# Graph layer: early maxima from the tenth sort level on, their one-hots on ScalarE, lane steps of the large sort between the small one's

**Trace summary.** How to read it: one execution, slowest core, us unless ns; L and a number is a source line. 1 busy time by engine, 2 the same in 40 slices (tenths; PEclk the granted TensorE clock), 3 DMA queues, 4 the chain that set the end, 5 groups by cost and what they waited for, 6 DMA issues and landing times. The chain is left out here.

```text
span 1333.8 us, 10382 instructions
## 1 busy us (share of the span) xinstructions
PE 340.1 (25%) x1872; PEld 227.0 (17%) x1872; DVE 847.1 (64%) x1936; ACT 155.4 (12%) x467; POOL 871.8 (65%) x906
## 2 busy tenths in 40 slices
PE   4861211110411122211221122112211221122486
PEld 3751101100300011101110111011101110011354
DVE  7999999999403545554555555554655555546586
ACT  3531100000100000000000000000000000000155
POOL 1027566551677777777777777777777777777572
PEclk9985555555555555555555555555555555555699
DMA  9433344443535666666666666666666666666355
GB/s 231 134 97 91 121 159 155 147 140 121 172 104 168 220 204 225 207 221 201 226 211 219 210 220 203 223 210 217 210 218 214 214 212 215 215 211 212 126 179 155
DMA packets 85707, 248.06 MB, mean 186 GB/s; under 512 B 19274, under 2 KB 27188, under 8 KB 85684
## 3 DMA queue, kind: packets, MB, share of 16 engines
q0 software_dynamic: 42592, 116.32, 31.1%
q1 hardware_dynamic: 42778, 131.09, 27.0%
q10 hardware_dynamic: 314, 0.40, 0.1%
HBM read 131.19 MB, written 116.55 MB: 186 GB/s over the span
## 5 line engine op out<-in xcount | busy, mean ns | idle before, releaser
L518 POOL DMA_INDIRECT ring<-h_rows,nbr_now x660 | 633.8, 960 | 201.0 <-issue 194.9
L1239 DVE SCALAR_TENSOR_TENSOR runmax<-runmax,same_now,ring 128x256 f32<-128x256 f32 x660 | 321.2, 487 | 412.8 <-DMA ring<-h_rows,nbr_now 395.5
L498 POOL DMA_INDIRECT ring<-h_rows,e_sorted x125 | 134.6, 1077 | 99.0 <-DVE runmax L1046 46.2
L678 PE MATMUL tp<-hot_i,hot_p 128*128 128x50 bf16 x660 | 35.5, 219 | 604.3 <-DVE hot_i L1216 604.3
L678 PEld LDWEIGHTS tp<-hot_i,hot_p 128*128 128x128 bf16 x660 | 29.5, 119 | 635.0 <-DVE hot_i L1216 635.0
L868 DVE TENSOR_TENSOR base<-base 128x256 f32<-128x256 f32 (+7 forms) x329 | 123.8, 376 | 6.2
L869 DVE TENSOR_TENSOR base<-base 128x256 f32<-128x256 f32 (+7 forms) x329 | 121.4, 369 | 0.0
L655 PE MATMUL mm_ps<-w_cat,xt 128*125 128x256 f32 x200 | 103.5, 672 | 23.0 <-ACT xt L565 23.0
L1214 DVE TENSOR_TENSOR hot_p<-bp,node_p 128x1920 bf16<-128x1920 f32 x44 | 94.7, 2153 | 6.4 <-issue 5.8
L565 ACT COPY xt<-xt_ps 128x250 f32<-128x250 f32 x150 | 55.2, 368 | 364.2 <-PE xt_ps L542 311.0
L507 POOL DMA_INDIRECT agg<-early_running_max,e_node_at x50 | 47.5, 950 | 49.4 <-DMA early_running_max<-runmax 34.4
(11 more groups left out here) (168 smaller groups left out, 479.5 us busy)
## 6 DMA issues: line engine op xcount, KB each, us to landing
running_max<-runmax SPq DMA_DIRECT2D x132, 512.0 KB
running_max<-runmax SPq DMA_DIRECT2D x44, 384.0 KB, 3.3
early_running_max<-runmax SPq DMA_DIRECT2D x25, 640.0 KB, 3.0
ring<-h_rows,nbr_now POOLq DMA_INDIRECT x660, 3.1
x_again<-in_x SPq DMA_DIRECT2D x50, 125.0 KB
agg<-in_x SPq DMA_DIRECT2D x10, 560.0 KB
h_rows<-runmax SPq DMA_DIRECT2D x10, 560.0 KB
out_y<-base SPq DMA_DIRECT2D x10, 560.0 KB
```

The costliest lines, as they stand in the source:

```text
L498: pool.indirect_dma_start(ring[:, r % E_SLOTS, :], None, h_dram[0:NODES, :], bass.IndirectOffsetOnAxis(ap=e_nbr[:, r:r + 1], axis=0)).then ...
L518: pool.indirect_dma_start(ring[:, h * HR + r, :], None, h_dram, bass.IndirectOffsetOnAxis(ap=nbr_now[:, h, r:r + 1], axis=0)).then_inc(s_r ...
L678: ins = pe.matmul(cnt_ps, hot_p[:, h, r, :], hot_i[:, h, r, :], start=False, stop=False, skip_group_check=True)
L1239: dve.scalar_tensor_tensor(out=runmax[:, slot, :], in0=runmax[:, slot - 1 if slot else 2 * HR - 1, :], scalar=same_now[:, h, r:r + 1], in1 ...
```

**Old kernel.**

| | before |
|---|---|
| time, median of 3 runs | 1337.89 us (1337.79 to 1338.86) |
| time of the profiled execution | 1335.72 us |
| its span in the profile | 1333.8 us |
| busy: PE, PEld | 340.1, 227.0 us |
| busy: DVE | 847.1 us |
| busy: ACT | 155.4 us |
| busy: POOL | 871.8 us |
| L518, POOL, 660 gathers of the large part | 633.8 us |
| L1239, DVE, their maxima | 321.2 us |
| L498, POOL, 125 gathers of the early part | 134.6 us |
| L1046, DVE, their maxima | 60.1 us |
| L507, POOL, 50 gathers of early results | 47.5 us |

**Computes.**

```python
# x (6250, 256) f32, src and dst (100000,) int32
neighbors = x[dst]
h = relu(neighbors @ fc_w + fc_b)
aggregated = maximum(segment_max(h, src, num_segments=6250), 0)
y = concat([x, aggregated], axis=1) @ weights_matrix
out = layernorm(x + y, axis=-1)          # no scale, no shift
```

**Change tried.** The constants move the start and the pace of the early maxima: they are now due from the iteration of the tenth sort level on, at 1.6 for each step, and are issued behind each half of a step instead of behind each run of steps. The one-hots of the early counts are made by ScalarE with 50 absolute distances and two long Relu operations for each 25 rounds, in place of two VectorE comparisons; they are counted one iteration later, and the row numbers are worked out ahead of the last iteration instead of the one before it. Lane steps of the large sort are put between steps of the small sort, and no longer only behind its turns. The bias rows are loaded earlier and split between GpSimd and ScalarE, with the first product waiting for them instead of the first transpose; the second load of x waits until the edges are there; the last stores of h and of the early maxima are made in two pieces.

```diff
 AHEAD = NT - 2 * BODIES
 LANE_TURNED = 1
 LANE_BACK = 2
-E_FIRST_STEPS = 8
-E_PER_STEP = 1.5
+LANE_EVERY = 3
+E_FIRST_STEPS = 4
+E_PER_STEP = 1.6
 MERGED_AHEAD = 3
...
-        E_COUNT_AFTER = list(range(E_ROUNDS // E_HOT))
+        E_HOT_AFTER = list(range(E_ROUNDS // E_HOT))
+        E_COUNT_AFTER = [n + 1 for n in E_HOT_AFTER]
+        E_DECODED = 13
         run_end = {LOGW: LOGW - 1}
...
             load_x(0)
             for part in PARTS:
                 sp.dma_start(src_in[part, E_COLS:EC], src_rows[part, E_COLS:EC]).then_inc(s_src, 16)
+            sp.wait_ge(s_src, 32)
+            sp.wait_ge(s_dst, 32)
             load_x(1)
...
-            pe.wait_ge(s_bias, len(BIAS_ROWS))
             h_turn(pe, 0)
             for k in range(E_LOG + 1, 2 * E_LOG + 1):
...
                         ins = pe.matmul(e_cnt_ps, e_hot_p[:, n, :], e_hot_i[:, n, :], start=(r == 0), stop=(r == E_ROUNDS - 1),
                                         skip_group_check=True)
                     ins.then_inc(s_e_hot_free, 1)
-                if k == LOGN - 1:
+                if k == LOGN:
                     pe.wait_ge(s_consts, 32)
...
                 act.copy(e_upper_half, e_back_ps[:, E_W // 2:E_W]).then_inc(s_e_up, 1)
                 h_evacuate(act, tiles_back(k))
             h_evacuate(act, range(E_LOG * TILES_A_LEVEL, NT))
+            def e_one_hots(c):
+
+                if c == 0:
+                    act.wait_ge(s_consts, 32)
+                    act.wait_ge(s_e_dec, E_DECODED)
+                else:
+                    act.wait_ge(s_e_hot_free, c)
+                for n in range(E_HOT):
+                    r = c * E_HOT + n
+                    act.activation(e_hot_p[:, n, :], cst[:, C_IOTA:C_IOTA + P], ACT.Abs, bias=e_minus_p[:, r:r + 1])
+                    ins = act.activation(e_hot_i[:, n, :], cst[:, C_IOTA:C_IOTA + NT], ACT.Abs, bias=e_minus_i[:, r:r + 1])
+                ins.then_inc(s_e_apart, 1)
+                act.wait_ge(s_e_apart, c + 1)
+                act.activation(e_hot_p, e_hot_p, ACT.Relu, bias=ones[:, 0:1], scale=-1.0)
+                act.activation(e_hot_i, e_hot_i, ACT.Relu, bias=ones[:, 0:1], scale=-1.0).then_inc(s_e_hot, 1)
+
             for k in range(LOGW + 1, LOGN + 1):
                 for n, h in enumerate((1, 0)):
 
...
                              pairs(tp[:, half(h)], 1 << (k - LOGW - 1))[1]).then_inc(s_up, 1)
                 act.wait_ge(s_tr, level_base(k, 5) + 3)
                 act.copy(upper_half, bp[:, half(1)]).then_inc(s_up, 1)
+                if k - LOGW - 1 in E_HOT_AFTER:
+                    e_one_hots(E_HOT_AFTER.index(k - LOGW - 1))
 
 
             def stage_neighbours(h, t):
...
                     lane_e = lane_k - 1
 
+            def fill(n):
+
+                for _ in range(n):
+                    if lane_k < LOGW - 1 or lane_k == LOGW - 1 and lane_e == lane_k - 1:
+                        lane_step()
+
             for k in range(E_LOG + 1, 2 * E_LOG + 1):
                 n = k - E_LOG
                 dve.wait_ge(s_e_up, 2 * n - 1)
@@ -955,8 +988,9 @@
                 e_exchange(pairs(e_fwd_ps, d)[0], e_upper.rearrange("p (a d) -> p a d", d=d), *pairs(e_keys[1 - now], d))
                 for e in range(n - 2, -1, -1):
                     e_apart(1 << e)
-                for _ in range(LANE_TURNED):
-                    lane_step()
+                    if e % LANE_EVERY == 1:
+                        fill(1)
+                fill(LANE_TURNED)
 
                 dve.wait_ge(s_e_up, 2 * n)
                 now = (e_steps - E_SETUP) % 2
@@ -965,15 +999,14 @@
                 e_exchange(e_back_ps[:, 0:E_W // 2], e_upper_half, out_low, out_high)
                 for e in range(E_LOG - 2, -1, -1):
                     e_apart(1 << e)
+                    if e % LANE_EVERY == 1:
+                        fill(1)
                 if k < 2 * E_LOG:
-                    for _ in range(LANE_BACK):
-                        lane_step()
+                    fill(LANE_BACK)
 
             assert e_steps == e_lane_end[2 * E_LOG]
 
-            while lane_k < LOGW - 1:
-                lane_step()
-            lane_step()
+            fill(LOGW * LOGW)
 
 
             def linked(semaphore, start=0):
...
             link(dve.tensor_scalar(e_node_t[:, :], e_node_f[:, :], 1.0 / NT, -(NT - 1) / (2.0 * NT), ALU.mult, ALU.add))
             link(dve.tensor_scalar(e_node_t[:, :], e_node_t[:, :], ROUNDER, None, ALU.add))
             link(dve.tensor_scalar(e_node_t[:, :], e_node_t[:, :], -ROUNDER, None, ALU.add))
-            link(dve.tensor_copy(e_node_p[:, :], e_node_t[:, :]))
-            link(dve.scalar_tensor_tensor(out=e_node_i[:, :], in0=e_node_t[:, :], scalar=float(-NT), in1=e_node_f[:, :],
-                                          op0=ALU.mult, op1=ALU.add))
-
-            dve.wait_ge(s_h, 2 + NT)
-            dve.wait_ge(s_consts, 32)
-            link(dve.tensor_copy(e_iota_ps, cst[:, C_IOTA:C_IOTA + P]))
-
-            def e_one_hots(c):
-                if c > 0:
-
-                    dve.wait_ge(s_e_hot_free, c)
-                rounds = slice(c * E_HOT, (c + 1) * E_HOT)
-                dve.tensor_tensor(e_hot_p, e_iota_ps.unsqueeze(1).to_broadcast([P, E_HOT, P]),
-                                  e_node_p[:, rounds].unsqueeze(2).to_broadcast([P, E_HOT, P]), ALU.is_equal)
-                dve.tensor_tensor(e_hot_i, e_iota_ps[:, 0:NT].unsqueeze(1).to_broadcast([P, E_HOT, NT]),
-                                  e_node_i[:, rounds].unsqueeze(2).to_broadcast([P, E_HOT, NT]), ALU.is_equal).then_inc(s_e_hot, 1)
+            link(dve.tensor_scalar(e_minus_p[:, :], e_node_t[:, :], -1.0, None, ALU.mult))
+            link(dve.scalar_tensor_tensor(out=e_minus_i[:, :], in0=e_node_t[:, :], scalar=float(NT), in1=e_node_f[:, :],
+                                          op0=ALU.mult, op1=ALU.subtract))
 
             e_round = 0
 
...
             e_due = -E_FIRST_STEPS * E_PER_STEP
             for k in range(LOGW, LOGN + 1):
                 if k > LOGW:
-                    if k - LOGW - 1 in E_COUNT_AFTER:
-                        e_one_hots(E_COUNT_AFTER.index(k - LOGW - 1))
-                    if k == LOGN - 1:
+                    if k == LOGN:
                         early_node_rows()
 
                     dve.wait_ge(s_up, level_base(k, 3) + 3)
@@ -1124,9 +1141,8 @@
                     for h in (1, 0):
                         for n in run:
                             half_step(k, h, n)
-                    if k > LOGW:
-                        e_due += E_PER_STEP * len(run)
-                        early_rounds(max(0, int(e_due) - e_round))
+                            e_due += E_PER_STEP / 2
+                            early_rounds(max(0, int(e_due) - e_round))
             early_rounds(E_ROUNDS)
```

More of the change, by code:

```diff
@@ L119, in build @@
         bias_next = sb("bias_next", [BIAS_K, D], BF16)
-        bias_last = sb("bias_last", [BIAS_K, D], BF16)
         bias_parts = sb("bias_parts", [BIAS_K, D], BF16)
@@ L145, in build @@
         e_node_t = sb("e_node_t", [P, E_ROUNDS], F32)
-        e_node_p = sb("e_node_p", [P, E_ROUNDS], BF16)
-        e_node_i = sb("e_node_i", [P, E_ROUNDS], BF16)
+        e_minus_p = sb("e_minus_p", [P, E_ROUNDS], F32)
+        e_minus_i = sb("e_minus_i", [P, E_ROUNDS], F32)
         e_last = sb("e_last", [P, 2], I32)
@@ L202, in build @@
         e_back_ps = bp[:, 0:P]
-        e_iota_ps = xt_ps[:, 0, 0:P]
         e_cnt_ps = mm_ps[:, 0, 0:NT]
@@ L229, in build @@
         s_e_hot = sem("early_onehots_ready")
+        s_e_apart = sem("early_distances_ready")
         s_e_hot_free = sem("early_onehots_free")
@@ L324, in e_turned_held @@
             return (e_turned_end[k] - E_SETUP) % 2
+        H_STORED = [32 * len(range(q, GROUPS, H_SETS)) + 32 * ((GROUPS - 1) % H_SETS == q) for q in range(H_SETS)]
+        E_STORED = [16 * len(range(q, E_ROUNDS // E_GROUP, E_SETS)) + 16 * ((E_ROUNDS // E_GROUP - 1) % E_SETS == q)
+                    for q in range(E_SETS)]
         E_HELD = e_lane_held(2 * E_LOG)
@@ L388, in _ @@
             for g in range(GROUPS):
-                sp.wait_ge(s_h, 2 + HG * (g + 1))
-                for part in PARTS:
-                    sp.dma_start(h_tiles[part, g * HG:(g + 1) * HG, :], hg[g % H_SETS][part, :, :]).then_inc(s_h_st[g % H_SETS], 16)
+                for a, e in ((0, 3), (3, HG)) if g == GROUPS - 1 else ((0, HG),):
+                    sp.wait_ge(s_h, 2 + HG * g + e)
+                    for part in PARTS:
+                        sp.dma_start(h_tiles[part, g * HG + a:g * HG + e, :], hg[g % H_SETS][part, a:e, :]).then_inc(s_h_st[g % H_SETS], 16)
             for g in range(E_ROUNDS // E_GROUP):
[L395 to L398, removed]
+                for a, e in ((0, 3), (3, E_GROUP)) if g == E_ROUNDS // E_GROUP - 1 else ((0, E_GROUP),):
+                    t0, slot = g * E_GROUP, g % E_SETS * E_GROUP
+                    sp.wait_ge(s_e_acc, t0 + e)
```

(31 more changed lines are left out.)

**After the run.** New time over old: 0.9892, so faster.

The changed kernel takes 1325.53 us (median of 5 runs, 1319.06 to 1327.65) against 1337.89 us before (5 runs, 1337.18 to 1340.48): ratio 0.9892, 95% interval 0.9863 to 0.9921. It is faster by 12.4 us, about a third of the 34 us that were forecast. Its runs also lie further apart than those of the kernel before; the profiled execution, 1319.06 us with a span of 1317.3 us, is the fastest of the five.

What follows compares the result with a forecast made beforehand. GpSimd's 660 late gathers bound the kernel, and VectorE's sort sets their start. Freeing 24.6 us, adding 6.4 us of maxima and smaller terms, moves the 50 gathers to 306.5 us, 34 us earlier: 1304 us, range 1293 to 1318.

Steps and rivals of the forecast that it cites:

- chain of 660 gathers: Late gathers GpSimd issues one after another from about 403 us; untouched by the change, so only the first issue, 403.4 us, counts.
- The 50 gathers of early results: Gathers of early rows on GpSimd, 62.7 us of work from 340.65 us; claimed to start at the last turn, 306.5 us.
- 24.6 us of one-hot comparisons: Early one-hots in the large sort, 17.4 + 7.2 us, claimed to be freed from VectorE and subtracted from the last turn's time.
- 19 us of one-hots per iteration: ScalarE's 50 small and two long operations per iteration: up to 23.4 us, brought near 19 by overlap.
- four waits of 2 us: VectorE needs ScalarE's result after some 17 us for the next turn; 2 us put down in each of four turns.
- The sum: Start of the 50 gathers: 316.66 - 24.6 + 6.4 = 298.5 us, less 2, plus ScalarE's turns and 2 for round trips: 306.5 us.
- Denser rounds waiting for their gathers: Part of the slower case: early rounds waiting for gathered rows, given no size of its own.
- the rival for the other side: ScalarE takes 28 us per iteration, five turns wait 10 us each, denser rounds wait for gathers: 1342 us; chance of slower 0.05.
- 2 us denser: At the kernel's beginning: a denser start claimed to bring the 50 gathers 2 us earlier.
- the forecast's other terms: Around the last turn: 6.4 us of maxima moved ahead, 2 us denser beginning, 2 us in each of four turns, 2 us round trips.

**Why the prediction was wrong.**

The forecast was 1304 us, 34 us less than before; the kernel took 1325.5, 12.4 us less. The forecast was right about what the time hangs on, the start of the gathers on GpSimd, and wrong in one assumption under its sum: that VectorE would never wait for the rows of the early part. It waited 34.2 us, mainly because the maxima now stand singly and slow the early gathers: with a wait behind each maximum the kernel took 1311.7 us, with the maxima in groups again 1306.8.

**Right: where the time is decided.** The forecast took the kernel's second part for a chain of 660 gathers, so that only the issue of the first one counts. It came 17.6 us earlier (403.4 to 385.8 us), and the profiled execution took 16.7 us less. The 50 gathers of early results start at the last turn of the large sort (where TensorE transposes it for the last time), because the early maxima and the row numbers are done by then, as forecast. The larger part of the gain comes from the 24.6 us of one-hot comparisons taken off VectorE: with them put back, and the rest left as changed, the kernel took 1333.8 us, so they are worth some 8 of the 12.4 us. What the earlier end of the maxima is worth alone was not run.

**Right: ScalarE is no obstacle.** The forecast was 19 us of one-hots per iteration and four waits of 2 us. In the profile an iteration's one-hots take 17.2 us (127.2 to 144.4 us): 388 and 323 ns long, the small operations overlap and a pair comes every 0.52 us. In the large sort VectorE waited for ScalarE once, 1.2 us, and that was at 126.35 us, ahead of the first one-hot. The Trainium skill (page "SBUF — State Buffer", section "Who interferes with whom") says ScalarE never waits on another engine for a port; the rows agree, as the one-hots keep a pitch of 0.51 to 0.54 us in all five iterations.

**Wrong: that VectorE alone sets the time of the last turn.** The sum subtracted VectorE's work, and took for granted that the early gathers, which before had waited 46.2 us for VectorE, would keep up. They did not. VectorE waited 34.2 us for gathered rows, and the turn came at 321.4 us instead of 306.5. "Denser rounds waiting for their gathers" was only named in the rival for the other side, without a price. The turn did not come 34 us late, because the sum left out a saving as well: single maxima also take away short stops of VectorE, 0.11 us each (the next operation starts 0.40 us after a single maximum, 0.51 us after one that another waits for). Between 113 us and the end of the early maxima there were about 126 of them before, and 29 up to the row numbers in the changed kernel, so some 11 us by estimate. With nothing for ScalarE instead of 8 us, 306.5 + 34.2 - 11 - 8 = 321.7 us, near the 321.4 measured. Two parts of the change made the gathers late:

- *The single maximum behind each half step.* Before, most maxima stood two to five in a row, each waiting for the one ahead of it, which left short gaps in VectorE's stream. Singly, between half steps, they leave none, and many gathers in such a stretch take 1.83 to 2.50 us on GpSimd instead of 0.95 (mean of all 1246 ns, before 1077). With the maxima put behind whole runs of steps again the kernel took 1306.8 us, the mean was 1072 ns and the wait 7.7 us. With the maxima left where they are and a wait behind each, which opens a gap of 0.03 us, it took 1311.7 us, with 1011 ns and 8.9 us. So 14 to 19 us of the missing 21 hang on this one part. What in the hardware holds the gathers was not measured by itself. The Trainium skill (same page and section) states that a VectorE instruction with two SBUF inputs contends with a GpSimd instruction that reads SBUF. The trace agrees in that the gathers ran at 0.95 us through the turn, where VectorE's first operand comes from PSUM, and slowed down in the half steps behind it.
- *The lane steps between the steps of the small sort.* These steps of the large sort now stand inside the small one, the sort of the early 16,000 keys. The forecast counted the beginning as 2 us denser. Instead the first early gather came at 104.6 us, 12 us later than before, since the small sort was held up and with it TensorE, which turns it and multiplies the h tiles in one queue. With that part alone undone the first gather came at 92.0 us and the kernel took 1314.1 us, 11 us less.

The two losses overlap: both feed the same wait for gathers, and undone one at a time they give back 19 and 11 us, more than the 21 that were missing. They must not be added.

**The size of the rest.** With the maxima in clumps the 50 gathers start at 308.1 us, 1.6 us off the forecast, and the time is 3 us off. That the forecast's other terms nearly cancel there is partly luck: the first group of maxima still waits 7.7 us for the late gathers, while the one-hots on ScalarE cost no wait where 8 us were put down. The cause of the wider spread of the times (1319 to 1328 us, against 1337 to 1340 before) is open: with the gap behind each maximum the runs lie within 3 us again, but with the one-hots on VectorE, where the gathers were slowest, they lie within 3.6 us too.

**What to carry to other kernels.**

When work is taken off the engine that sets the time, look at who waited for it: a supplier that stood idle 46 us before may be the next limit, and its rate has to be priced at the new pace. Where GpSimd issues gathers, look at what VectorE does meanwhile: here a stream of operations on SBUF alone, without gaps, slowed them, and a short wait in the stream paid for itself. And work put between the steps of a chain also delays everything that shares a queue with that chain.

**What the runs showed of the hardware.**

A gap of 0.03 us in VectorE's stream for every maximum decided whether an early gather took 1011 or 1246 ns on GpSimd. The slow gathers have recurring lengths, about 1.83 and 2.50 us, in every kernel that had many of them, and the traces show when they end. Of the 31 gathers of 1.4 us or more in the changed kernel 22 end 0.90 to 0.92 us after a single maximum has begun, 8 end 0.81 to 0.90 us after a gap in VectorE's stream has begun, and one 0.91 us after a half step has begun that reads PSUM. The two lengths differ by 0.67 us, and so nearly do the distances from one maximum to the next with one half step between or with two: 1.07 us (288.22 to 289.29 in the timeline of the changed kernel) and 1.73 us (289.29 to 291.02). So the gathers need not wait until the stream stops; most of the long ones end at a fixed time after the start of a maximum. Why there, no run shows. A gather that began while VectorE's first operand came from PSUM, with at least 0.3 us of that to go, took no more than 0.95 us: 11 gathers of the changed kernel, and 85 of the other six kernels.

The kernel before already had a hint, one gather in a stretch in which VectorE did half steps alone, without a gap from 100.93 to 107.89 us (two gathers ahead of it in this stretch took 0.95 and 1.02 us). Its timeline:

```profile
103.54 5.17 POOL L498 DMA_INDIRECT ring<-h_rows,e_sorted  x1 [0.30 <-issue]
```

It took 5.17 us and ended at 108.71 us, 0.82 us after the first short gap: in VectorE's timeline an operation ended at 107.89 us and the next began at 107.92. With the one-hots on VectorE 42 of 125 gathers took 1.4 us or more, against 31 with them on ScalarE.
